# Projection stage: the stores of two intermediate tensors issued by SyncE between its loads, one of them in two parts

## The edit

SyncE issues all transfers of the stage's images, in one order: the first load of the image three ahead, the first four of seven token chunks of the residual, the second load, Y, and the last three chunks of the residual. Each part of the residual has a semaphore of its own, and ScalarE waits for the first before step 0 and for the second before step 8. GpSimd only rounds. The conditions for a load are as before.

```diff
-        strr = [s.sem(f"r_stored{k}") for k in range(2)]
+        strr = [[s.sem(f"r_stored{k}_{p}") for p in ("top", "rest")] for k in range(2)]
...
+        RTOP = 4
...
-            def image(i, first):
-                for k in range(2):
-                    for hf in range(2):
-                        u = 4 * i + 2 * k + hf
-                        if not (first and k == 0):
-                            sp.wait_ge(oqd, u - 1)
-                        for h in range(2):
-                            sp.dma_start(oi[hf][64 * h:64 * h + N], s.od[bass.ds(u, 1)].rearrange("u h n j w f -> (u h) n j w f")[h]).then_inc(ld[hf], 16)
-            peeled(sp, IMG // 2, image)
+            def load(u, hf, first):
+                if not first:
+                    sp.wait_ge(oqd, u - 1)
+                for h in range(2):
+                    sp.dma_start(oi[hf][64 * h:64 * h + N], s.od[bass.ds(u, 1)].rearrange("u h n j w f -> (u h) n j w f")[h]).then_inc(ld[hf], 16)
+
+            def store_r(m, k, part, lo, hi):
+                dst = s.rd[bass.ds(m, 1)].rearrange("i (t p) n -> (i p) t n", t=2)
+                sp.dma_start(dst[:, :, lo:hi], r[k][:, :, lo:hi]).then_inc(strr[k][part], 16)
+
+            def image(i, loads):
+                for k in range(2):
+                    m = 2 * i + k
+                    if loads(k):
+                        load(2 * m + 6, 0, False)
+                    sp.wait_ge(re, 2 * NTC * m + 2 * RTOP)
+                    store_r(m, k, 0, 0, RTOP * TCH)
+                    if loads(k):
+                        load(2 * m + 7, 1, False)
+                    sp.wait_ge(ye, NY * (m + 1))
+                    sp.dma_start(s.yd[:, :, bass.ds(m, 1)].rearrange("b p i c x q -> p (b i) (c x q)"),
+                                 y[k][:].rearrange("p (b c) x q -> p b (c x q)", c=CB)).then_inc(sty[k], 16)
+                    sp.wait_ge(re, 2 * NTC * (m + 1))
+                    store_r(m, k, 1, RTOP * TCH, TOK)
+
+            for u in range(6):
+                load(u, u % 2, u < 2)
+            with sp.Fori(0, IMG // 2 - 2) as i:
+                image(i, lambda k: True)
+            image(IMG // 2 - 2, lambda k: k == 0)
+            image(IMG // 2 - 1, lambda k: False)
...
@@ GpSimd
-                    pool.wait_ge(ye, NY * (m + 1))
-                    pool.wait_ge(re, 2 * NTC * (m + 1))
-                    pool.dma_start(s.yd[:, :, bass.ds(m, 1)].rearrange("b p i c x q -> p (b i) (c x q)"),
-                                   y[k][:].rearrange("p (b c) x q -> p b (c x q)", c=CB)).then_inc(sty[k], 16)
-                    pool.dma_start(s.rd[bass.ds(m, 1)].rearrange("i (t p) n -> (i p) t n", t=2), r[k][:]).then_inc(strr[k], 16)
@@ ScalarE
-                        if not first and x == 0:
-                            act.wait_ge(strr[k], 16 * i)
+                        if not first and x in (0, 2 * RTOP):
+                            act.wait_ge(strr[k][x // (2 * RTOP)], 16 * i)
```

More of the change, by code:

```diff
@@ L1065, in _ @@
             sp.wait_ge(ones, 3)
-            def image(i, first):
-                for k in range(2):
-                    for hf in range(2):
-                        u = 4 * i + 2 * k + hf
-                        if not (first and k == 0):
-                            sp.wait_ge(oqd, u - 1)
-                        for h in range(2):
-                            sp.dma_start(oi[hf][64 * h:64 * h + N], s.od[bass.ds(u, 1)].rearrange("u h n j w f -> (u h) n j w f")[h]).then_inc(ld[hf], 16)
-            peeled(sp, IMG // 2, image)
+            def load(u, hf, first):
[7 more added lines that the diff above has]
+            def image(i, loads):
+                for k in range(2):
+                    m = 2 * i + k
[17 more added lines that the diff above has]
+            for k in range(2):
+                sp.wait_ge(sty[k], 16 * IMG // 2)
+                for part in range(2):
+                    sp.wait_ge(strr[k][part], 16 * IMG // 2)
         @blk.gpsimd
@@ L1117, in _ @@
             images(pool, image)
-            for k in range(2):
-                pool.wait_ge(sty[k], 16 * IMG // 2)
-                pool.wait_ge(strr[k], 16 * IMG // 2)
             pool.wait_ge(lst, 64)
```

## What the kernel has to compute

```python
# x: (16, 192, 56, 56) float32; fq = fake quantization to int8 steps by the largest magnitude
qkv = fq(xw) @ fq(Wqkv, axis=0).T + bqkv          # xw: windows of 7 x 7 tokens
q, k, v = fq(q * SCALE), fq(k), fq(v)
attn = softmax(fq(fq(q @ k.T) + fq(bias)))
out = fq(attn @ v) @ fq(Wout, axis=0).T + bout    # the projection: this stage
residual = x = out
y = depthwise_conv_7x7(x) + dw_b
y = layernorm_over_channels(y) * ln_g + ln_b
y = gelu(y @ w1 + b1)
y = grn_g * (y * nx) + grn_b + y                  # nx: norm over the image
return residual + y @ w2 + b2
```

## Baseline

| | |
|---|---|
| time, median of 3 runs | 5272.45 us (5269.44 to 5273.74) |
| the profiled execution's own time | 5274.63 us |
| span of its profile | 5272.5 us |
| first Y eviction on ScalarE, last on VectorE, starts | 2720.7 and 3166.6 us |
| busy from 2928 to 2984 us | TensorE 32.34, VectorE 27.16, ScalarE 31.50, GpSimd 13.79 of 56 us |
| Y store, per image | 2880 KB, lands a median 28.3 us after issue (2850 to 3070 us) |
| residual store, per image | 2352 KB, lands a median 38.1 us after issue (same stretch) |
| loads, per image | 4 transfers of 588 KB |
| issue of the Y and of the residual store on GpSimd | 1.49 and 0.65 us |

### One profiled run, no edit

How to read it: one execution, slowest core, us unless ns; L and a number is a source line. 1 busy time by engine, 2 the same in 40 slices (tenths; PEclk the granted TensorE clock), 3 DMA queues, 4 the chain that set the end, 5 groups by cost and what they waited for, 6 DMA issues and landing times. The chain is left out here.

```text
span 5272.5 us, 116409 instructions
## 1 busy us (share of the span) xinstructions
PE 4052.1 (77%) x40394; PEld 2565.1 (49%) x40394; DVE 4000.4 (76%) x6728; ACT 3276.6 (62%) x5602; POOL 1510.9 (29%) x1844
## 2 busy tenths in 40 slices
PE   1686766774877777787845666999579999999999
PEld 1333544452666666666634443444244545455554
DVE  7797999999988888888954550000689999999985
ACT  0665777773878777787835663444456666666664
POOL 0201111111655555555632220000132222222210
PEclk9997778776999999999977788999789999999999
DMA  7773666664332232232237777887212222222222
GB/s 305 209 209 95 167 163 160 168 162 100 85 79 78 76 87 76 76 79 78 70 131 272 255 257 264 293 283 269 85 69 74 87 84 89 81 89 77 80 69 66
DMA packets 227873, 724.65 MB, mean 137 GB/s; under 512 B 30346, under 2 KB 128138, under 8 KB 206794
## 3 DMA queue, kind: packets, MB, share of 16 engines
q1 hardware_dynamic: 203402, 589.58, 38.3%
q0 software_dynamic: 24128, 130.26, 6.9%
HBM read 428.25 MB, written 291.50 MB: 137 GB/s over the span
## 5 line engine op out<-in xcount | busy, mean ns | idle before, releaser
L848 POOL TENSOR_TENSOR exp_lo<-exp,exp_hi 128x294 f16<-128x294 f32 x1024 | 779.7, 785 | 557.1 <-ACT exp_hi L919 554.5
L1610 PE MATMUL out_psum<-gelu_hi,w_parts 128*128 128x448 f16 x2016 | 605.7, 355 | 58.3 <-DVE w_parts L1786 31.1
L944 DVE SCALAR_TENSOR_TENSOR logit_int<-attn_int,scalars,bias_products 128x588 f16<-128x588 int8 x512 | 507.2, 991 | 120.2 <-ACT attn_int L925 91.0
L925 ACT ACTIVATE attn_int<-p_psum,scalars 128x588 int8<-128x588 f32 x512 | 384.7, 751 | 335.3 <-PE p_psum L455 309.6
L1646 ACT ACTIVATE gelu_pair<-h_psum,b_rows,w_unscale 128x448 f32<-128x448 f32 x448 | 324.5, 728 | 413.7 <-PE h_psum L1562 225.9
L1682 DVE BATCH_NORM_STATS2 ln_stats<-z_img 128x6 f32<-128x192 f32 x448 | 126.0, 344 | 558.0 <-DMA z_img<-zd 557.5
L890 PE MATMUL o_psum<-a_v,exp_hi 128*128 128x34 f16 x6144 | 383.3, 179 | 209.2 <-DVE a_o L968 196.4
L1346 PE MATMUL conv_psum<-c_in,toeplitz 128*128 128x448 f16 (+1 forms) x2304 | 466.4, 364 | 64.4 <-DMA dwb<-in_L_conv_dw_b_dram 64.3
L1562 PE MATMUL h_psum<-ln_parts_T,w_hi 128*128 128x448 f16 x2016 | 494.6, 354 | 18.9 <-DVE w_in L1745 16.9
L1610 PE MATMUL out_psum<-gelu_lo,w_parts 128*128 128x448 f16 x1344 | 476.0, 354 | 0.0
L890 PEld LDWEIGHTS o_psum<-a_v,exp_hi 128*128 128x128 f16 x6144 | 340.9, 96 | 276.5 <-issue 200.1
(11 more groups left out here) (313 smaller groups left out, 9725.0 us busy)
## 6 DMA issues: line engine op xcount, KB each, us to landing
k_diag<-kd SPq DMA_DIRECT2D x128, 384.0 KB, 5.1
toeplitz<-gd SPq DMA_DIRECT2D x48, 1024.0 KB, 16.8
yd<-y_out POOLq DMA_DIRECT2D x16, 2880.0 KB, 27.4
c_in<-yd SPq DMA_DIRECT2D x24, 1920.0 KB, 9.2
zd<-c_out POOLq DMA_DIRECT2D x24, 1792.0 KB, 13.8
z_img<-zd SPq DMA_DIRECT2D x16, 2688.0 KB, 9.4
x_chunk<-in_x_dram SPq DMA_DIRECT2D x12, 3136.0 KB, 10.1
x_img<-in_x_dram SPq DMA_DIRECT2D x16, 2352.0 KB, 15.9
```

Of the source, the lines that this page charges most:

```text
L848: last = nc.gpsimd.tensor_tensor(el[r][:, :, 2 * a, 0:N], src[:, :, a], eh[r][:, :, 2 * a, 0:N], ALU.subtract)
L925: nc.scalar.activation(a1[l % 2][:].rearrange("p (g n) -> p g n", g=G), pp[:, 0:G, 0:HG * N], ACT.Copy, scale=col(s, CP)).then_inc(a1d, 1)
L944: v.scalar_tensor_tensor(a2[r][:], a1[(l - LAG_A2) % 2][:], col(s, RAT), s.bpart[:], ALU.mult, ALU.add).then_inc(a2d, 1)
L1610: last = nc.tensor.matmul(po[:, t, 0:TCH], w, hx[:, f, cols], start=f == 0 and x == 0, stop=f == NF - 1 and x == len(steps) - 1)
```

## Measured

About level: a run takes 0.2% less time than it did.

The changed kernel takes 5264.23 us, median of 19 runs, against 5274.53 us, median of 19 runs of the kernel before: a ratio of 0.998, with a 95% interval of 0.9971 to 0.999. That is about 10 us faster, where 89 us were forecast. The profiled execution has a span of 5262.6 us.

The account below looks back on a forecast made before the run. Bound per image: the larger of 20.6 us compute and 22.2 us transfer. Sixteen images take 355 us against 446, 91 less; some 3 us back, about 5 lost: about 89 saved, 5184 us, range 5155 to 5225.

Parts of the forecast that it names:

- Step 1: Image stage: undisturbed, two Y stores follow each other by 20.6 us, taken as the compute time of one image.
- Step 2: ScalarE's waits at every second image's start, 77.7 us for the residual and 51.1 us for Y, would nearly vanish.
- Step 3: Image stage: 7.77 MB per image at 350 GB/s takes 22.2 us; sixteen images take 355 us against 446.
- Step 4: Small terms beside the 91 us: some 3 us back from the shorter last store, about 5 us lost to imperfect packing.
- The 5 us for imperfect packing of one queue: Loss forecast because all the stage's transfers share one in-order queue: about 5 us off the saving.
- The last store: End of the image stage: a shorter last store was to give some 3 us back.
- The named rival: One in-order queue moves 960-byte Y packets at 270 GB/s: 28.8 us per image, about 5287 us; no chance of its own.

## Looking back

### Why the prediction was wrong

The main cause of the small gain is the uneven load on the DMA engines: the loads of 49 partition rows run on seven of the sixteen engines, and those seven need about 28 us per image in the changed kernel, whoever issues the stores. With loads of 48 rows and one row, and nothing else altered, the changed kernel took 5194.95 us instead of 5264.23.

**Step 1, compute alone needs 20.6 us per image: right.** In the last images of the changed kernel, where no loads remain, two Y stores follow each other by 3153.53 - 3133.99 = 19.5 us, and with even loads the last two steps are 20.9 and 20.3 us.

**Step 2, the 128.8 us of waiting for the two stores would nearly vanish: wrong.** The wait for the residual went from 77.7 us to nothing, so sending it in two parts did what was forecast. The wait for Y rose from 51.1 to 126.6 us. The sum hardly moved, 128.8 to 126.6 us, since the wait was for DMA engines and only changed the transfer it was spent on. With loads of 48 rows and one row it fell to 64.2 us. The forecast also had Y behind one half-unit load only. In fact SyncE was held 20.6 us per image by the issue of the residual's last part, and Y left 9.9 us after it was ready.

**Step 3, an image's 7.77 MB move at 350 GB/s in 22.2 us: the step that failed.** The bytes were right, but the rate was taken from stretches with stores alone, which use all sixteen engines. A load of 49 rows does not. The sum for one of the seven, with the mean packet durations of the changed kernel, is: 196 load packets / 7 = 28, x 0.483 = 13.5 us; 3072 Y packets / 16 = 192, x 0.049 = 9.4 us; residual 12 x 0.314 + 12 x 0.258 = 6.9 us. That is 29.8 us, against a measured 27.9; packet records on one engine overlap a little, since the share reads up to 1.06 where all engines are full. One of the other nine has 16.3 us. The mean, (7 x 29.8 + 9 x 16.3) / 16 = 22.2 us, is just what was forecast, and is the time of none of them. The Trainium skill, DMA: Bandwidth & Descriptors, in its section on why a DMA increments its semaphore by 16 and not by 1, says that a transfer is spread over the largest number of engines up to 16 that divides the slowest dimension of its access patterns; for 49 rows that is 7. The trace agrees: 0.44 to 0.47 of the 16 engines are busy where only loads or the rest of the seven engines' work is left, and the semaphore of such a load changes seven times as its data land, against 16 times for a store.

The row was there to be read. The trace of before has the stretch with load packets alone at 46.7% of the engines. The prediction read a mean DMA share of 75% over 56 us as room for a quarter more. It was seven engines full nearly all the time and nine busy for a little over half of it: in only 6% of the slices of 1 us from 2750 to 3100 us did the share fall under 0.42. The same sum for one of the seven gives 14.1 us of loads, 8.7 of Y and 6.8 of the residual there, 29.6 us, with 29.5 measured. The sums of the two kernels, 29.6 and 29.8 us, are alike, so with these loads the order of the stores had little to win.

**Step 4, the other terms: small.** The 5 us for imperfect packing of one queue had no row behind it; no run measures it by itself. With even loads an image took 23.3 instead of 22.2 us, which is 18 us over 16 images. The last store did not give 3 us back. From the last Y store's issue to the first transfer of the convolution stage 22.1 us passed before (3167.93 to 3190.01) and 25.1 us after (3153.53 to 3178.58).

**The named rival, short packets on one queue at 270 GB/s: not the cause.** With 1,091 of 1,121 packets being Y packets and no loads, the single queue moved 305 GB/s (3136 to 3140 us), and with loads of 48 rows and one row the same queue and the same Y packets moved 334 GB/s. That the changed kernel moved 278 GB/s on average and took 27.9 us per image, near the rival's 270 and 28.8, has another cause. By packet durations Y costs an engine 192 x 0.049 = 9.4 us after and 38.4 x 0.227 = 8.7 us before, in packets of 4,800 bytes, a difference of 0.7 us per image.

**Where the 10 us come from.** With loads running, the image takes 27.9 us instead of 29.5: 12 steps from the first Y store to the thirteenth are 335.2 against 354.5 us, 19.3 us less. The first Y store goes out 5.3 us later, the last three images take 0.4 us less, and the stage's end is 3.0 us slower. That leaves the 11.4 us by which the convolution's first transfer starts earlier (3190.01 to 3178.58). The forecast's 27.9 us per image before was a mean over all 16 images, the last three of which have no loads beside them; counted in that way, from the first to the last Y eviction, the change took the stage from 446 to 429 us, where 355 were forecast.

**What the forecast was worth once the engines are even.** With loads of 48 rows and one row in both kernels, the change takes the time from 5258.28 to 5194.95 us, 63 us less. With loads of 49 rows it brings 10 us. Making the loads even in the kernel before brings only about 17 us, since the stores issued together still land after 25.3 and 32.4 us and hold every second image. Each of the two removes a limit that the other leaves standing; together they bring 80 us. A spacing of 23.3 us against the forecast 22.2 us shows that the sum was nearly right for evenly used engines.

**A rival that was tested and fell.** After the change the issue of the last residual part holds SyncE for 20 us per image, and the next load goes out late; so the held SyncE, not the DMA engines, could have set the pace. With the Y store alone given back to GpSimd, no issue held SyncE for more than about 2 us, but the Y stores stayed 28.5 us apart and GpSimd waited 227.2 us for loads (245.0 us in the changed kernel). The Y store itself still left late in that run, a median 9.4 us after its image's last eviction. Lateness alone was not the limit either: with even loads Y left 7.3 us late, and the time fell by 69 us. Twice as many load transfers, still of 49 rows each, left the time at 5260.32 us. Loads of 28 and 21 rows, with 20 instead of 28 load packets on the fullest engine, took 5233.71 us, in between.

What stays open is why a load packet takes longer (0.483, 0.577, 0.676 us) the more engines share the loads, and whether the single row always lies on the same engine.

### What to carry to other kernels

Before a DMA sum is made with a total rate, look for the level of the DMA share in short stretches in which one kind of transfer runs alone: a steady 0.44 was seven engines of sixteen here, and the time of a stage is then the work of the fullest engine, not the bytes over the total rate. Row counts such as 49 are worth splitting: 48 and one here brought 69 us in the changed kernel and 17 us in the kernel before. When two limits lie close together, test a change with the other limit removed as well, or its worth is not seen.

### What the runs showed of the hardware

- SyncE is held when it issues a transfer behind a store of 3,072 short packets on its queue: 20.6 us on average with seven engines full, 14.0 us with the loads spread over all, and 14.8 us in the last image with no loads at all. With the store on GpSimd's queue the same issues took 0.3 to 1.6 us.
- One transfer of 49 rows from SyncE is carried by seven engines, of 48 rows by 16, of 28 by 14, of 21 by seven, and of one row by one, by the steps of its semaphore in the traces.
- The same store goes out in packets of 960 bytes from SyncE and mostly of 4,800 bytes from GpSimd; per engine and image 9.4 against 8.7 us.
- A DMA engine counted as busy is not an engine at its best: with the loads even and the stores from GpSimd, a load packet of 12,288 bytes took 0.84 us on average against 0.50 on seven engines, and the DMA share was 0.96 at 282 GB/s, while the changed kernel with even loads moved 334 GB/s at 1.04.
